# Edge weights of a graph attention layer: the transposed write moves from ScalarE's exponential to VectorE's subtraction

## What was changed

VectorE's subtraction no longer works in place. It reads `edge` and writes into `edge_p` through a view that steps over the targets for neighbouring elements, 125 float16 (250 bytes) apart. The exponential reads and writes `edge_p` in its own order. The waits move along: that for the weighted sums of the tile two before, which read the same half of `edge_p`, goes from ScalarE to VectorE, and the next match waits for the subtraction of two tiles before instead of its exponential.

```diff
                 def edge_exp(i, u):
                     t = 2 * i + u
                     wait(act, c_P, t + 1)
-                    wait(act, c_agg, t - 1)
-                    act.activation(edge_p[:, u, :, :].rearrange("p c d -> p d c"), edge[:, u, :, :], ACT.Exp,
+                    act.activation(edge_p[:, u, :, :], edge_p[:, u, :, :], ACT.Exp,
                                    bias=bits[:, 0:1], scale=LN2).then_inc(c_E, 1)
...
                 def one_hot(i, u):
                     t = i * 2 + u
-                    wait(dve, c_E, t - 1)
+                    wait(dve, c_P, t - 1)
                     dve.tensor_tensor(edge[:, u, :, :], edge_iota, mid(relw[:, bass.ds(t * CH, CH)], T),
                                       ALU.is_equal).then_inc(c_hot, 1)
...
                 def edge_weights(i, u):
                     t = i * 2 + u
                     wait(dve, c_wide, t + 1)
-                    dve.tensor_tensor(edge[:, u, :, :], edge[:, u, :, :], edge_base, ALU.subtract).then_inc(c_P, 1)
+                    wait(dve, c_agg, t - 1)
+                    dve.tensor_tensor(edge_p[:, u, :, :].rearrange("p c d -> p d c"), edge[:, u, :, :], edge_base,
+                                      ALU.subtract).then_inc(c_P, 1)
```

## What the kernel has to compute

```python
scores = h_src @ a_s + h_tgt @ a_t
mx = jnp.maximum(jax.ops.segment_max(scores, tgt, num_segments=N), -1000000000.0)
ex = jnp.exp(scores - mx[tgt])
se = jax.ops.segment_sum(ex, tgt, num_segments=N)
attn_weights = ex / (se[tgt] + 1e-10)
agg = jax.ops.segment_sum(h_src * attn_weights[:, None], tgt, num_segments=N)
...
x = x + _L1_gnn_ref(xn, edge_index, ...) + _L1_mix_ref(xn[None], ...)[0]
x = x + _L1_ffn_ref(_layernorm(x, axis=-1)[None], ...)[0]   # 8 experts, top 2
```

## Baseline

| | before |
|---|---|
| median of the timed runs | 3808.9 us |
| the profiled execution's own time | 3807.48 us |
| span of its profile | 3805.7 us |
| PE busy | 3036.1 us (80%) |
| DVE busy | 2129.1 us (56%) |
| ACT busy | 1652.3 us (43%) |
| POOL busy | 1977.0 us (52%) |
| DMA, mean | 95 GB/s |
| mean granted TensorE clock | 0.896 of 2.4 GHz |

### One profiled run, no edit

How to read it: one execution, slowest core, us unless ns; L and a number is a source line. 1 busy time by engine, 2 the same in 40 slices (tenths; PEclk the granted TensorE clock), 3 DMA queues, 4 the chain that set the end, 5 groups by cost and what they waited for, 6 DMA issues and landing times. The chain is left out here.

```text
span 3805.7 us, 50456 instructions
## 1 busy us (share of the span) xinstructions
PE 3036.1 (80%) x14540; PEld 2523.9 (66%) x14540; DVE 2129.1 (56%) x6109; ACT 1652.3 (43%) x2271; POOL 1977.0 (52%) x2088
## 2 busy tenths in 40 slices
PE   4897799999999999999965476667766676666767
PEld 2554688888888888888855365656656566565666
DVE  5676565656566665656432455545555555555553
ACT  2552233333333333333323455555555555565553
POOL 1243765656565665656113655555545555455540
PEclk7998899999999999999975788888888888888888
DMA  4344333333333333333122322333323333233320
GB/s 132 103 137 162 105 113 105 114 108 112 109 115 104 112 108 107 114 105 115 44 93 54 97 81 79 87 85 87 85 77 90 87 85 85 75 93 88 83 72 9
DMA packets 227546, 362.75 MB, mean 95 GB/s; under 512 B 48621, under 2 KB 169505, under 8 KB 227486
## 3 DMA queue, kind: packets, MB, share of 16 engines
q0 software_dynamic: 86400, 236.97, 22.3%
q1 hardware_dynamic: 138576, 122.51, 11.0%
q10 hardware_dynamic: 2510, 2.56, 0.2%
HBM read 304.20 MB, written 57.70 MB: 95 GB/s over the span
## 5 line engine op out<-in xcount | busy, mean ns | idle before, releaser
L415 POOL DMA_INDIRECT ring<-xtab,idx x900 | 941.8, 1046 | 270.2 <-issue 269.6
L1700 POOL DMA_INDIRECT ring<-htab,idx x900 | 928.4, 1032 | 273.5 <-issue 273.5
L1361 ACT ACTIVATE h<-ps,bn 128x250 f32<-128x250 f32 x800 | 400.8, 555 | 906.4 <-PE ps L1157 721.5
L2148 ACT ACTIVATE kT_all<-hot,bits 128x2250 f16<-128x2250 f16 x50 | 502.8, 10056 | 144.6 <-DVE hot L2276 144.3
L2032 PE MATMUL ps<-ring,kT_all 128*125 128x257 f16 x900 | 304.8, 360 | 168.0 <-ACT kT_all L2148 168.0
L2078 PE MATMUL ps<-uT,W 128*128 128x250 f32 x1600 | 372.2, 378 | 29.3 <-ACT uT L2175 29.3
L1157 PE MATMUL ps<-h,W 128*128 128x250 f32 x1600 | 372.6, 375 | 18.6 <-ACT h L1361 18.6
L1285 PE MATMUL ps<-Wo,h 128*125 128x256 f32 x1600 | 380.2, 380 | 3.7 <-ACT h L1361 1.2
L1157 PE MATMUL ps<-uT,W 128*128 128x250 f32 x1600 | 379.5, 380 | 1.8 <-ACT h L1361 1.8
L2097 PE MATMUL ps<-W,h 128*125 128x256 f32 x1600 | 377.6, 381 | 1.0 <-ACT h L2188 1.0
L2188 ACT ACTIVATE h<-ps,cols 128x250 f32<-128x250 f32 x400 | 160.4, 468 | 448.9 <-PE ps L2078 448.3
(11 more groups left out here) (350 smaller groups left out, 4811.4 us busy)
## 6 DMA issues: line engine op xcount, KB each, us to landing
ring<-xtab,idx POOLq DMA_INDIRECT x900
ring<-htab,idx POOLq DMA_INDIRECT x900
htab<-hrow SPq DMA_DIRECT2D x25, 252.0 KB
htab<-h SPq DMA_DIRECT2D x25, 252.0 KB
xtab<-Wo SPq DMA_DIRECT2D x25, 250.0 KB
nslow_d<-zeros SPq DMA_DIRECT2D x25, 250.0 KB
base<-nslow_d SPq DMA_DIRECT2D x25, 250.0 KB
xin<-in_x SPq DMA_DIRECT2D x25, 250.0 KB
```

The source lines that it names most:

```text
L415: pool.indirect_dma_start(ring16[:, u, c, 0:2 * D], None, xtab, bass.IndirectOffsetOnAxis(ap=idx[:, u, c:c + 1], axis=0)).then_inc(b_rows[ ...
L1361: act.activation(target[:, m, :], ps[bank][:, m * D:m * D + TP], ACT.Relu, bias=bn[:, layer, 1, 2 * e + m:2 * e + m + 1], scale=bn[:, laye ...
L1700: pool.indirect_dma_start(ring16[:, u, c, 0:2 * ROW1], None, htab16, bass.IndirectOffsetOnAxis(ap=idx[:, u, c:c + 1], axis=0)).then_inc(c_ ...
L2148: act.activation(edge_p[:, u, :, :].rearrange("p c d -> p d c"), edge[:, u, :, :], ACT.Exp, bias=bits[:, 0:1], scale=LN2).then_inc(c_E, 1)
```

## Expected

TensorE was taken to bound the second half, with gaps ending at the exponentials. Two places times 25 pairs times 5.0 us saved 250 us, clock and gathers cancelling, giving 3565 us, range 3450 to 3835 us.

## On the chip

The changed kernel takes 3958.51 us (median of 4 runs, 3957.47 to 3961.19) against 3806.89 us of the kernel before in the same comparison: ratio 1.04, 95% interval [1.0382, 1.0418], about 152 us slower. The profiled execution has a span of 3955.7 us; the mean granted TensorE clock fell from 0.896 to 0.874.

What follows compares the result with a forecast made beforehand.

Steps and rivals of the forecast that it cites:

- both exponentials of a pair lie on TensorE's path: Second-half loop: TensorE idles 122.1 us (22 waits) until the exponential and 276.0 us (23 waits) until the routing-weights copy behind it.
- The exponential in place at 2.0 us: ScalarE, both places of a pair: writing in order, the exponential takes 2.0 us instead of 10.04, 8.0 us less.
- The subtraction at 4.3 us: VectorE, both places of a pair: the strided write raises the subtraction from 1.32 to 4.3 us, 3.0 us more.
- the term of 250 us: Second-half loop: subtraction plus exponential falls from 11.4 to 6.3 us, giving back 5.0 us in two places times 25 pairs.
- The rival of a slow write as a matter of memory, at about 3835 us: Both places: subtraction takes the 10.04 us itself, 11.4 us become 12.0, about 3835 us; slower by over 0.2%: 0.25.
- tighter gathers would cancel against a better clock: Second-half loop: shorter idle stretches may cost less clock and gathers get tighter; taken to cancel, with no size given.

## Afterwards

### Why the prediction was wrong

**The main cause.** The change made the kernel 152 us slower because the slow transposed write went to an instruction with two operands in SBUF, and such an instruction of VectorE holds GpSimd's gathers for as long as it runs. In the changed kernel one gather in each tile takes 9.96 us instead of 0.95, rows arrive late, VectorE and then TensorE wait for them, and a pair takes 74.8 us instead of 68.8. With one operand of the same 9.9 us subtraction taken from PSUM, gathers fell from 1433 to 973 ns and the kernel took 3807.7 us, a ratio of 1.0004 [0.9994, 1.0013] to the kernel before. With a third of the gathers left out, the 9.9 us subtraction left as it was and one hold of 9 us left in each pair instead of two, it took 3810.4 us.

**That both exponentials of a pair lie on TensorE's path: right.** With the subtraction writing in order, subtraction and exponential took 1.3 + 2.2 us and the kernel 3526.58 us, a ratio of 0.9263 [0.9248, 0.9279]. Shortening this pair of instructions pays. By the prediction's own sum 3.5 us instead of 11.4 would give at most 336 us (25 pairs, 5.55 us in one place and 7.9 in the other); 280 were measured, with 77 us of new waiting behind late rows.

**The exponential in place at 2.0 us: right.** It took 2.17 us.

**The subtraction at 4.3 us: the step that failed first.** The price of a strided float16 write on VectorE was taken from a strided read, 4327 ns. A strided read does cost that (4163 ns in a subtraction with both reads permuted), but the write cost 9.93 us, more than twice as much. The nearest row for a strided float16 write was in the trace, 10.04 us on ScalarE, and it was used for the rival alone, because it belonged to another engine. Measured alone, that write took 9.90 us on VectorE and 9.93 us on ScalarE. The price went with the write. Subtraction and exponential together went from 11.4 to 12.1 us and not to 6.3, so the term of 250 us, 25 pairs times two places times 5.0 us, had nothing left in it. That alone makes no loss: the kernel with the PSUM operand has the same 12.1 us and lost nothing. The 152 us come from what the prediction gave no price at all, the gathers beneath the longer instruction.

**The rival of a slow write as a matter of memory, at about 3835 us: right about the write, and short by about 124 us.** It said that VectorE would now be held as long as ScalarE had been and that this would cost about 0.7 us in each place. What it described is what the kernel with the PSUM operand does, and that kernel took 3807.7 us: the engine held cost nothing that can be seen, since the wait for the routing weights grew from 12.0 to 12.6 us in each pair while that for the exponential fell from 5.55 to 4.7 us. What was missing was a third engine.

**That tighter gathers would cancel against a better clock: wrong here, and the second step that failed.** The gathers were named and then not costed. GpSimd was busy for 847.55 of 1510 us of the second half of the program and the trace before already held the sign: while VectorE's short subtractions and products of 1.3 us ran, single gathers took up to 2.1 us instead of 0.95. Eight microseconds more of the same, twice in a pair, were a readable risk. The mean granted clock moved the other way, from 0.896 to 0.874; part of that fall comes without held gathers too, since it was 0.885 with the operand from PSUM. With the subtraction writing in order both things that the prediction set against each other were there: the clock rose to 0.926, and VectorE waited 77.4 us for gathered rows.

The Trainium skill, page "GPSIMD Engine Reference", section "1. Specifications", says that GpSimd's interfaces to SBUF are shared with VectorE, and lists contention with instructions in a two-port mode or with two inputs in SBUF. This case agrees: 9.15 us for a gather beneath two operands in SBUF, 0.95 us beneath one in PSUM or a single source. No run here has an instruction known to be in a two-port mode.

The Trainium skill, page "SBUF — State Buffer", section "Door 1: The DMA port swizzle", says that SBUF has lines of 16 bytes and that bfloat16, a 16-bit type, can be stepped for free up to 8 elements. The float16 writes here agree in that a step beyond one such line costs no more (2369 ns at 16 bytes, 2246 at 32), and disagree on the steps that should be free: 500 float16 elements took 716, 1314 and 2369 ns at 4, 8 and 16 bytes. The measurement decides.

### What to carry to other kernels

A transposed 16-bit write cost the same on VectorE and on ScalarE, so price it from any row of such a write in the trace, not from a read and not from a float32 one; moving it between these two engines saved nothing, and leaving the step out saved 280 us. Before a long instruction goes to VectorE, look at what GpSimd does meanwhile: if it gathers and its chain has little slack, keep one operand in PSUM or use a form with a single source (measured for a copy with a permuted write, not for faster forms). The sign in a trace is a gather that ends within a microsecond after a VectorE instruction. And count where the slack lies: GpSimd waited 19 us in a pair before, in two waits, and 18 us of hold still cost 6.

### What the runs showed of the hardware

- A permuted write of 2250 float16 elements takes 9.9 us on VectorE and ScalarE alike, in a subtraction or a copy (VectorE) or an exponential (ScalarE); in order it takes 1.33 us (subtraction) and 2.08 us (exponential). In float32, permuted, 4.34 and 4.38 us; in order 2.50 and 2.08 us.
- The float16 write slows step by step: 442, 716, 1314, 2369 and 2246 ns for 500 elements at steps of 2, 4, 8, 16 and 32 bytes.
- A permuted read with a write in order is far cheaper, 4.16 us for the same 2250 elements.
- A VectorE instruction with two operands in SBUF stops a gather of GpSimd until it ends, with slow reads as well as with slow writes: the gather takes 9.15 us beneath 9.90 us and 4.05 beneath 4.16, and ends 0.3 to 0.8 us after it. ScalarE's 9.93 us write doesn't, with gathers at 0.95 us beneath it. Whether the same holds for other work of GpSimd was not tried.
